# Expert gathers of a graph-and-experts kernel: eight in a row instead of twice four

### What does this kernel compute?

```python
x = x + gnn(_layernorm(x), adj, ...)      # aggregate, 128->512, rmsnorm, silu, 512->128
x = x + ffn(_layernorm(x), ...)

def ffn(x, ...):
    gate_logits = x @ gate_w + gate_b
    topk_vals, topk_idx = jax.lax.top_k(gate_logits, 2)
    topk_w = jax.nn.softmax(topk_vals, axis=-1)
    h = relu(einsum('bsh,ehf->bsef', x, w1) + b1)          # 16 experts, 128 -> 256
    expert_out = einsum('bsef,efh->bseh', h, w2) + b2      # 256 -> 128
    moe = sum(topk_w[..., None] * take_along_axis(expert_out, topk_idx, 2), axis=2)
    y = x + moe
    return (y - mean(y)) / sqrt(var(y) + EPS) * gamma + beta
```

### What does the change do?

One inner wait is taken out of the gather loop. BURST stays in the scatters (L505).

```diff
                 pool.nop(nofuse=True)
                 for n in range(GB * TOPK):
-                    if n and n % BURST == 0:
-                        pool.wait_ge(moe_in[g % RINGM], 16 * (GB * TOPK * (g // RINGM) + n))
-                        pool.nop(nofuse=True)
                     nc.gpsimd.indirect_dma_start(
                         moe_of(g)[:, n // TOPK, n % TOPK, :], None, results,
                         bass.IndirectOffsetOnAxis(place[:, g, n:n + 1], 0)).then_inc(moe_in[g % RINGM], 16)
```

### Where does the old version spend its time?

How to read it: one execution, slowest core, us unless ns; L and a number is a source line. 1 busy time by engine, 2 the same in 40 slices (tenths; PEclk the granted TensorE clock), 3 DMA queues, 4 the chain that set the end, 5 groups by cost and what they waited for, 6 DMA issues and landing times. The chain is left out here.

```text
span 1023.6 us, 19075 instructions
## 1 busy us (share of the span) xinstructions
PE 786.7 (77%) x4717; PEld 602.4 (59%) x4718; DVE 632.9 (62%) x2292; ACT 525.6 (51%) x1123; POOL 507.7 (50%) x540
## 2 busy tenths in 40 slices
PE   5999999898898999667899999998878778710000
PEld 4677777686676877555677777776656556510000
DVE  3689888787978778548466657675454544432123
ACT  2698998787788887632233344544323333320111
POOL 2015656666565656664025544555455454555553
PEclk9999999999999999869799999999788888765555
DMA  5364445444444412326567777777556556421212
GB/s 152 133 226 159 165 165 164 156 166 155 155 163 159 142 64 68 100 75 175 148 162 186 186 196 200 206 215 206 153 138 169 155 150 166 135 88 46 59 57 67
DMA packets 141531, 149.20 MB, mean 146 GB/s; under 512 B 18835, under 2 KB 113059, under 8 KB 141222
## 3 DMA queue, kind: packets, MB, share of 16 engines
q1 hardware_dynamic: 122614, 111.13, 36.0%
q0 software_dynamic: 16384, 34.11, 11.8%
q10 hardware_dynamic: 2480, 3.40, 1.2%
HBM read 83.02 MB, written 65.55 MB: 145 GB/s over the span
## 5 line engine op out<-in xcount | busy, mean ns | idle before, releaser
L508 POOL DMA_INDIRECT dispatched<-rows,slot_i x256 | 250.4, 978 | 219.5 <-issue 132.5
L532 POOL DMA_INDIRECT work<-results,place x184 | 180.1, 979 | 218.9 <-DMA work<-results,place 81.1
L867 ACT ACTIVATE hid<-bank,wts 128x256 f32<-128x256 f32 x286 | 119.8, 470 | 290.0 <-PE bank L704 289.8
L704 PE MATMUL bank<-tut,wts 128*128 128x256 f32 x572 | 167.1, 420 | 49.9 <-DVE tut L1275 44.3
L719 PE MATMUL bank<-w_all,hid 128*128 x1144 | 178.6, 303 | 0.0
L1297 DVE SCALAR_TENSOR_TENSOR tout<-bank,gate,tin 128x128 f32<-128x128 f32 x274 | 83.8, 347 | 130.3 <-PE bank L719 126.7
L719 PEld LDWEIGHTS bank<-w_all,hid 128*128 128x128 f32 x1144 | 150.2, 205 | 18.7 <-issue 3.3
L704 PEld LDWEIGHTS bank<-tut,wts 128*128 128x128 f32 x572 | 108.2, 211 | 65.0 <-DVE tut L1275 48.0
L564 PEld LDWEIGHTS bank<-w_sb,work 128*128 128x128 f32 x1024 | 129.9, 203 | 16.6 <-issue 13.6
L564 PE MATMUL bank<-w_sb,work 128*128 128x128 f32 x1024 | 133.2, 287 | 0.5 <-ACT work L852 0.5
L558 PE MATMUL bank<-agg,w_sb 128*128 128x512 f32 x256 | 125.2, 612 | 0.0
(11 more groups left out here) (195 smaller groups left out, 1093.0 us busy)
## 6 DMA issues: line engine op xcount, KB each, us to landing
tin<-dispatched SPq DMA_DIRECT2D x143, 132.0 KB, 2.7
wts<-in_w_exp SPq DMA_DIRECT2D x143, 129.0 KB
results<-tout SPq DMA_DIRECT2D x26, 704.0 KB, 4.9
results<-tout SPq DMA_DIRECT2D x137, 128.0 KB
xs<-in_x SPq DMA_DIRECT2D x32, 256.0 KB, 4.2
adj_sb<-in_adj_t SPq DMA_DIRECT2D x32, 256.0 KB
rms_b<-r_row SPq DMA_DIRECT2D x32, 256.0 KB, 3.5
out<-agg SPq DMA_DIRECT2D x32, 256.0 KB, 2.4
```

What stands on the lines that cost most here:

```text
L508: nc.gpsimd.indirect_dma_start(dispatched, bass.IndirectOffsetOnAxis(slot_i[:, k, n:n + 1], 0), rows[:, k, n // TOPK, n % TOPK, :], None). ...
L532: nc.gpsimd.indirect_dma_start(moe_of(g)[:, n // TOPK, n % TOPK, :], None, results, bass.IndirectOffsetOnAxis(place[:, g, n:n + 1], 0)).th ...
L704: last = nc.tensor.matmul(hid_ps[n % 2][:, c * TILE:(c + 1) * TILE], wts[:, k, c * P:(c + 1) * P], tut[:, n % 2, :], start=True, stop=True)
L867: last = nc.scalar.activation(hid[:, n % 2, c, :], hid_ps[n % 2][:, c * TILE:(c + 1) * TILE], ACT.Relu, bias=wts[:, k, F + c:F + c + 1], s ...
```

### What were the times without the change?

| | us |
|---|---|
| median of 3 runs | 1020.55 |
| lowest and highest | 1013.7, 1026.52 |
| the profiled execution | 1025.41 |
| its span, first to last instruction | 1023.6 |

### Faster or slower?

The kernel now needs 7.2% less time.

The changed kernel takes 948.82 us in the median (938.4 to 951.64, ten runs), the kernel before, in runs beside it, 1021.19 us (1013.7 to 1027.67). The ratio is 0.9276, with a 95% interval of 0.9239 to 0.9314: some 72 us less. Forecast were 947 us and 73.8 us less. The profiled execution took 946.3 us, with a span of 944.5.

What follows compares the result with a forecast made beforehand. The prediction took POOL's gather chain as the bound from 527 us to the end. Stage savings, less a longer busy stage, gave 73.8 us off the 1020.55 us median: 947 us, range 932 to 970.

Steps and rivals of the forecast that it cites:

- the three stages: Gather groups while tiles run freely, while tiles wait, and after tiles end: 2.77, 2.16 and 2.07 us saved a group.
- The head's idle: POOL's wait ahead of each group's first gather: taken unchanged at 3.08, 3.09 and 2.45 us by stage.
- the 3.2 us: Sign of being right: one idle of 2.4 to 3.2 us ahead of each eight gathers on POOL.
- The runs of eight scatters: Phase one's scatters, evidence for an unchanged head idle: 2.15 to 4.09 us behind eight, no longer than behind four gathers.
- A: Stage of gather groups while the tiles run freely: groups 0 to 19, period 13.24 us instead of 16.01.
- the period in B: Time a gather group takes while the tiles wait for gathers, groups 20 to 23: 13.01 us instead of 15.17.
- the tiles end: Sign of being right: the last tile's output, with PE busy till about 846 us.
- The longer landing: Rival: gathers land later with more underway; 0.8 us more in 24 groups gives 966 us; chance 0.12, no gain 0.04.
- Tiles didn't hold up a group: Rival: POOL's wait for late tile outputs replaces the removed one; 16 us, 963 us; chance 0.04.
- The stall behind the fourth gather: Rival: POOL can't issue a fifth gather until an earlier one lands; +7.2 us a group, 1250 us; chance 0.03.

Runs made afterwards that it cites:

- e1_first12: Kernel before with the inner gather wait removed from groups 0 to 11 alone: 985.12 us, ratio 0.9696 to the kernel before.
- e4_twos: Kernel before with a landing wait ahead of every second gather, 2 more in a group: 1164.03 us, ratio 1.1474 to the kernel before.
- e5_sixteen: Changed kernel with the head wait at every second group alone, so runs of sixteen gathers: 910.09 us, ratio 0.8997 to the kernel before.
- e2_moved: Kernel before with the landing wait at each group's head removed and the inner one kept: 947.34 us, ratio 0.9314 to the kernel before.
- e8_met_wait: Kernel before with the inner wait made to wait for the group before, already landed: 947.73 us, ratio 0.9342 to the kernel before.
- e3_no_waits: Kernel before with both gather landing waits removed, inner and head: 885.73 us, ratio 0.8725 to the kernel before.
- e7_all_free: Kernel before without POOL's gather landing waits, inner and head, and without the scatters' inner wait: 847.25 us, ratio 0.8361 to the kernel before.

### Why the prediction came out as it did

**Bound.** It stood on the gather chain, from the chain that ended last and POOL's unbroken row of gathers. e1_first12 shows this directly for the stage in which nobody waits for a gather yet: twelve waits taken out there alone gave 3.0% (2.2 to 3.9).

**The price of a wait.** Forecast were 2.77, 2.16 and 2.07 us for the three stages, 2.3 in the mean. Measured by dose, each against its neighbour: 32 fewer waits give 72.4 us (2.26 each), e4_twos' 64 more cost 149.6 (2.34 each), e5_sixteen's 16 fewer give 37.6 (2.35 each). In the other two jobs, 32 fewer give 67.1 us (e2_moved, 2.10 each) and 65.8 (e8_met_wait, 2.06 each); the kernel before ran at 1014.4 and 1013.5 us there, and not at 1021.2. So the price is 2.1 to 2.35 us, and that the forecast of 73.8 us came within 1.4 us of the measured 72.4 is closer than these runs can tell: that much of it is luck.

Nor is all of an idle the landing. The chain that ended last has one such wait of the kernel before step by step:

```profile
1005.89 2.56 DMA work<-results,place
1008.45 0.02 issue
1008.48 0.02 POOLq L531
1008.49 0.72 issue
1009.21 0.94 POOL work L532
```

The gather starts at 1005.89, POOL has written it 0.94 us later, and it lands at 1008.45. POOL's next gather starts 0.76 us after that, where without a wait 0.30 us lie between two. Of the 2.08 us that this wait costs, 1.62 are the landing and 0.46 are POOL getting under way again. In e4_twos the step from a landing to the next gather is 0.76 us too, in the median of its 127 waits. A met wait has neither part.

**The head's idle.** It was the open cost, taken as unchanged between 2.4 and 5.85 us. It is 3.20 in the mean of groups 1 to 19 (3.08 forecast), 3.39 in groups 20 to 23 (3.09) and 2.4 behind the tiles. Seven of the 31 heads are above the 3.2 us that the prediction named as a sign of being right. The runs of eight scatters were the right row to lean on, though the prediction read it too kindly: its 4.09 us is longer than any idle behind four gathers (at most 3.45), and only the mean of the scatters' idles, 87.0/32 = 2.7 us, is no longer.

In the stretch with the longest idles, up to 3.89 us, the DMA share is 0.79. The idles go with the DMA share of their own moment: in the changed kernel seven of them lie where it is below 0.3, 2.37 us in the mean, and 19 where it is 0.7 or more, 3.28 us. That this load is the cause was not tried by itself. It agrees with what the page "DMA: Bandwidth & Descriptors" of the Trainium skill, cited in the prediction, says of the memory's latency in "Latency and other measured facts".

**The stages, from the first gather on.** Group 20 was forecast 264.8 us after it and came 265.0 after; group 24 316.8 and 318.3; group 31 402.7 and 404.0; the last group 19.8 and 19.9. In all 423.9 us against 422.6. The mis-sized term is the period in B: 13.32 instead of 13.01 us, because its head idle grew by 0.3. That A came out to 0.01 us (13.25 for 13.24) is in part luck: its head idle is 0.12 us longer than forecast, but the eight gathers of a group were written in 7.87 us where before they took 8.04. That the tiles end at 838 and not at 846 is mostly the earlier start of this execution; its 6.6 us are no gain of the change. The profiled spans differ by 79.1 us, of which these are part; from the first gather on it is 72.5, as the medians have it. VectorE's first wait before was at group 10 (1.20 us), not at group 11 as the prediction read; nothing in its sum rests on that. A single pair of profiles would have claimed too much.

**Rivals.** The longer landing came in a small way, 19 x 0.12 + 4 x 0.3 = 3.5 us. Tiles didn't hold up a group here; they do in e3_no_waits, where a group of gathers takes 10.0 to 11.0 us without a wait and meets the tiles' 10.3. The stall behind the fourth gather is refuted by the changed kernel's own 0.30 us and by e3_no_waits: nothing stalls in far longer runs. The page "Perfetto Trace Analysis" of the Trainium skill, in "DMA Instruction — SWDGE (GPSIMD)", has a descriptor buffer that can fill. No run here shows it filling, and with some three gathers underway none tries how much fits. Nor do the runs of eight scatters, from which the prediction took that eight fit.

**What I hadn't asked.** The prediction used the scatters as evidence only. Their own mid-group wait was worth half as much as the change or more (40.6 us against 65.8 in one job, a ratio of 0.032 against 0.072 across jobs): 87 us of idle on an engine that looked idle half the time, and behind it a buffer that another engine waited for.

### What carries over to other kernels?

Where one engine issues many small DMAs and is the chain that sets the time, count its waits for landings and multiply by the idle behind one, less the gap that is there without a wait. The cost is the last landing and the engine's getting under way again, nearly the same behind 2, 4, 8 or 16 transfers, so it is paid by the wait and not by how many transfers lie between two waits. (The size of a transfer was not varied here.) Keep such a wait only where a buffer or a reader needs it, and put it at the reader. Then ask the same of every other loop that throttles itself, also in a phase where the issuing engine looks half idle: it may hold a buffer that others wait for.

### What did the runs show of the hardware?

A gather of 128 rows of 512 bytes costs POOL mostly 0.94 us (0.98 in the mean) and 0.30 us to the next one. When POOL waits for it, 2.2 to 4.0 us of idle follow, whether it is the last of 2 or of 16. In e3_no_waits, when the tiles are over and VectorE works off groups 23 to 29 without pause (838.75 to 861 us), the gathers on POOL get slower, 1.15 and 1.37 us in turn:

```profile
840.55 1.15 POOL L527 DMA_INDIRECT work<-results,place  x1 [0.31 <-issue]
842.01 1.37 POOL L527 DMA_INDIRECT work<-results,place  x1 [0.30 <-issue]
```

Group 29 takes 12.5 us there instead of 10.0. The slow gathers begin and end within 2 us of VectorE's dense work, and e5_sixteen and e7_all_free show such a stretch too; that one causes the other was not tried.
